# Mixture stages and chunk stage written out, start reordered, weighting of the second mixture moved

### What is the reference?

```python
def block0(x):
    xn = layernorm(x)
    s = softmax_attention(xn @ w_qkv + b_qkv, heads=16) @ w_proj + b_proj   # head size 8
    w, i = top_k(softmax(xn @ router_w), 2)
    y = (gelu(xn @ w1[e]) * (xn @ v1[e])) @ w2[e]                           # F = 352
    return x + s * silu(sum_k(w[k] * y[i[k]]) + bias)

def block1(x):
    xn = layernorm(x)
    q, k, v = xn @ Wq.T, xn @ Wk.T, xn @ Wv.T
    kv = cumsum(einsum('blhd,blhe->blhde', k, v), axis=1)
    y = einsum('blhd,blhde->blhe', q, kv)
    s = per_head(L @ L.T, y) @ Wc.T                                         # L lower triangular
    w, i = top_k(softmax(xn @ Wr + br), 2);  w = w / sum(w)
    h = gelu(xn @ Wi[e] + bi[e]) * sigmoid(xn @ Wg[e] + bg[e])              # F = 512
    y = layernorm(xn + h @ Wo[e] + bo[e]) * gamma[e] + beta[e]
    return x + s * silu(sum_k(w[k] * y[i[k]]))
```

### What does the change do?

- The mixtures' loops on every engine and the chunk loop are written out; the attention's loop stays.
- Start: x comes in three parts, four loads that the setup doesn't read are issued later, the first projection moves from the seventh sequence to the fourth, zeroing moves between engines, and the choice of experts of block 0 is spread between the row maxima of attention step -2 (with totals and positions in step -1). Within attention the high and low halves, their stores and the group loads change places; filler matmuls are dropped in steps 1 to 28 and 14 are added at step 0.
- Chunk stage: chunk 0 is computed ahead of the routing, the positions go to bank 0, the output product stands behind the projection, VectorE takes the outer product 30, GpSimd takes 3, fillers go from 24 to 14, and the first weights of the second mixture are loaded at the seventh step.
- Second mixture: each row carries its weight, and ScalarE scales the rows before they are scattered. The last combination then adds two rows, and its product with the attention is taken by VectorE instead of GpSimd.

The core of the diff; mechanical replacements of `Fori` by `range` are shown once.

```diff
-            for m in range(0, 4):
-                step(m, m, 0, lambda n, m=m: 0 <= m + n < TOK_TILES)
...
+        def chunk_steps(eng, step, first=0):
+            for m in range(first, TOK_TILES + 3):
                 step(m, m, 0, lambda n, m=m: 0 <= m + n < TOK_TILES)
         def load_output(eng, b, n):
...
-        N_A, N_B = 8, 8
+        N_A, N_B = 4, 12
+        X_PARTS = ((0, 2), (2, 4), (4, SEQS))
...
+            sp.wait_ge(vaug_const, 1)
+            sp.dma_start(q_halves[:, :, 24:32, :].rearrange("b h r c -> (b h) (r c)"),
+                         vaug.rearrange("p a t h r -> p (a t h r)")).then_inc(ld_b, 16)
+            sp.dma_start(wproj[:, :], w_proj).then_inc(ld_b, 16)
+            sp.dma_start(bproj_bc[:, :], b_proj.partition_broadcast(P)).then_inc(ld_b, 16)
+            sp.dma_start(fbias_bc[:, :], ffn_bias.partition_broadcast(P)).then_inc(ld_b, 16)
+            sp.dma_start(br_bc[:, :], br.partition_broadcast(P)).then_inc(ld_b, 16)
             for n, w in enumerate((Wq, Wk, Wv, Wc)):
                 sp.dma_start(w4[:, n, :], w).then_inc(ld_b, 16)
             sp.dma_start(ltri[:, :], Ltri.rearrange("h e f -> (h e) f")).then_inc(ld_b, 16)
...
             def attend(u, g, b, now):
+                if now.load:
+                    load_group(u, g, b if g == 0 else b + 1)
+                if now.low:
+                    max_rows(u + 1, (g + 1) % 2, (g + 1) % GROUPS)
                 if now.halves:
                     store_halves(b + 2)
-                if now.low:
-                    max_rows(u + 1, (g + 1) % 2, (g + 1) % GROUPS)
-                if now.load:
-                    load_group(u, g, b if g == 0 else b + 1)
             store_halves(0)
...
+                if m == 6:
+                    expert_loads(1, first=True)
             sp.wait_ge(xlo_set[1], 2)
             chunk_head(load_chunk)
             sp.wait_ge(xlo_set[1], SEQS)
             chunk_steps(sp, load_chunk)
-            expert_loads(1, first=True)
             expert_loads(1)
             load_outputs(1)
             for b in range(SEQS):
...
             def diagonal_weights():
                 pool.wait_ge(ld_b, 16 * N_B)
                 pool.tensor_copy(ldiag[:, :, :], spread(ltri[:, :], 1, [P, HEADS, HD])).then_inc(pool_con, 1)
-                pool.wait_ge(pool_con, 20)
-                keep(kmask[:, :], [[32, 4]], 25, -1)
+                pool.wait_ge(pool_con, 21)
                 keep(ldiag[:, :, :], [[-HD, HEADS], [-1, HD]], 0, 1)
...
             def norm_and_scatter(L):
                 if L == 0:
-                    pool.wait_ge(slots_zero, 32)
+                    pool.wait_ge(slots_zero, 2 * N_SLOT)
                 else:
                     pool.wait_ge(xn_set[1], SEQS)
-                    for m in (0, 1, 2):
+                    for m in range(4):
                         outer(m)
                 for n in range(2):
...
+                    pool.tensor_copy(xn[:, :, D + 1:DX], wsel[:, :, n:n + 1]).then_inc(row_set, 1)
+                    pool.wait_ge(row_set, 4 * L + 2 * n + 2)
                     for t in range(TOK_TILES):
                         c = 2 * t + n
                         m = (n * TOK_TILES + t) // 4 * 2 + 4
-                        if L == 1 and t % 4 == 2 and m < TOK_TILES:
+                        if L == 1 and t % 4 == 2 and m < TOK_TILES - 2:
                             outer(m)
                         pool.indirect_dma_start(
                             out=slots_x[L], out_offset=bass.IndirectOffsetOnAxis(ap=pos[:, c:c + 1], axis=0),
...
             experts(0)
             for b in range(SEQS + 1):
-                if b < SEQS:
+                if 1 <= b < SEQS:
                     gated(0, b)
                 if b >= 1:
                     token_root(1, b - 1)
             norm_and_scatter(1)
             experts(1)
...
                 for b in range(SEQS):
-                    if L == 0 and b == 4:
+                    if L == 0 and b == 2:
                         columns()
-                    if L == 0 and b == 6:
-                        pe.wait_ge(setup_ev, 1)
+                    if L == 0 and b == 3:
+                        pe.wait_ge(setup_ev, 2)
                         project(1, 0, 7)
                         project(0, 0, 6)
...
                 if L == 1:
-                    chunk_head(chunk, -1)
-                    for _ in range(24):
+                    chunk_head(chunk, -1, 1)
+                    for _ in range(14):
                         pe.matmul(ps[:, 3, :], wq_hi[:, 0, :], xT_hi[:, 0, :], start=True, stop=True)
             def totals(L, bank):
...
+                        pe.wait_ge(vaug_set, 1)
+                        for _ in range(14):
+                            keep_busy(u)
...
-                if isinstance(u, int):
+                if isinstance(u, int) and (u < 1 or u > 28):
...
-                if now(-3):
-                    pe.wait_ge(y1T_set, m - 2)
-                    if now(0):
-                        pe.wait_ge(qT_set, m + 1)
-                    pe.matmul(ps[:, 5, P:2 * P], y1T[:, (s - 3) % 2, :], wcomb[:, :], start=True, stop=True
-                              ).then_inc(out1_mm, 1)
                 if now(3):
                     r = (s + 3) % 4
...
                     pe.matmul(bank, xs[:, r, 0, :], w[0], start=True, stop=False)
                     pe.matmul(bank, xs[:, r, 0, :], w[1], start=False, stop=False)
                     pe.matmul(bank, xs[:, r, 1, :], w[0], start=False, stop=True).then_inc(qkv_mm, 1)
+                if now(-3):
+                    pe.wait_ge(y1T_set, m - 2)
+                    if now(0):
+                        pe.wait_ge(qT_set, m + 1)
+                    pe.matmul(ps[:, 5, P:2 * P], y1T[:, (s - 3) % 2, :], wcomb[:, :], start=True, stop=True
+                              ).then_inc(out1_mm, 1)
                 if now(0):
                     if s % 2 == 0:
...
+                        if L == 1 and f < 2 and not first:
+                            weighted(i - 2, r, (2 * f, 2 * f + 1))
+                        if L == 1 and last and f == 3:
+                            weighted(i - 1, 1 - r, range(4))
+                def weighted(i, r, part):
+                    act.wait_ge(y_set[1], i + 1)
+                    for q in part:
+                        act.activation(ysb[:, r, q, :], ysb[:, r, q, :], copy_f, scale=wnow[:, r, q:q + 1]
+                                       ).then_inc(rows_weighted, 1)
                 high_rows(0, 0)
                 tile(0, 0, 0, first=True)
                 tile(1, 1, 0, first=True)
-                with act.Fori(1, TILES // 2) as k:
+                for k in range(1, TILES // 2):
...
-            def first_rows(L, b):
-                r = b % 2
-                act.wait_ge(gathered[b % 4], 64 * L + 32 * (b // 4 + 1))
-                if b >= 2:
-                    act.wait_ge(silu_set[L], b - 1)
-                for q in range(QT):
-                    ins = act.activation(zg[:, r, q, :], yg[:, b % 4, 0, q, :], copy_f,
-                                         scale=wsel[:, b * QT + q, 0:1])
-                ins.then_inc(z_first, 1)
             def normed(L, b):
...
+                if b == 4:
+                    act.wait_ge(setup_ev, 2)
+                    high_half(0, 0, 7)
+                    high_half(0, 1, 6)
                 if b >= 1:
                     high_tokens(0, b - 1)
-                if b == 7:
-                    act.wait_ge(setup_ev, 1)
-                    high_half(0, 0, 7)
-                    high_half(0, 1, 6)
-            act.wait_ge(setup_ev, 2)
-            for g in range(GROUPS):
-                act.activation(Ks[:, g, :], krows[:, :].to_broadcast([P, SEQ]), copy_f).then_inc(ks_const, 1)
             exponentials(0)
-            act.wait_ge(slots_zero, 16)
+            act.wait_ge(slots_zero, N_SLOT)
             act.wait_ge(vaug_const, 2)
             steps(act, attend)
...
+            def first_candidates(L):
+                dve.wait_ge(z_set[L], 1)
+                link(dve.scalar_tensor_tensor(pick[:, :, :], logits[:, :, :], 0.0, spread(key8[:, :], 1, S3),
+                                              ALU.is_ge, ALU.mult))
+            def second_candidates():
+                link(dve.tensor_reduce(top[:, :, 1], elog[:, :, :], AX, ALU.max))
+                link(dve.tensor_tensor(pick[:, :, :], elog[:, :, :], spread(top[:, :, 1], 2, S3), ALU.is_ge))
+                link(dve.tensor_tensor(pick[:, :, :], pick[:, :, :], spread(key8[:, :], 1, S3), ALU.mult))
+            def choice(k):
+                link(dve.tensor_reduce(kmax[:, :], pick[:, :, :], AX, ALU.max))
+                link(dve.tensor_tensor(hot[:, :, k, :], pick[:, :, :], spread(kmax[:, :], 2, S3), ALU.is_equal))
+            def first_out(L):
                 dve.wait_ge(e_set[L], 1)
-                link(dve.tensor_reduce(esum[:, :], elog[:, :, :], AX, ALU.add))
-                for k in range(2):
```

(147 more changed lines are left out.)

141 lines of the change are left out of this document (69 added, 72 removed).

### What does the profiler show before the change?

One profiled execution on the slowest core, in us unless ns is written; L12 is line 12 of the kernel. 1 busy time (PEld: TensorE's weight loads), 2 busy tenths in 40 slices (PEclk: granted clock), 3 DMA queues, 4 the chain that ended last, 5 costly groups with the idle time before them and its releaser, 6 DMA issues.

```text
span 1135.2 us, 21081 instructions
## 1 busy us (share of the span) xinstructions
PE 981.6 (86%) x5622; PEld 637.3 (56%) x5624; DVE 861.7 (76%) x1872; ACT 612.8 (54%) x1186; POOL 587.2 (52%) x631
## 2 busy tenths in 40 slices
PE   4689999999999999989999927899888999999920
PEld 3533343343434344378888817655557888888810
DVE  7577799898889999245555547799874989999946
ACT  5225688786878878733333316133325655666614
POOL 6248333433444440025555546387871767777754
PEclk9999899998999999999999965799998999999965
DMA  9774425344353531236666551122243666776535
GB/s 296 262 242 151 139 83 147 126 136 154 107 185 108 162 137 56 84 104 202 194 198 196 165 141 45 37 67 68 72 146 120 186 208 195 212 216 206 174 97 157
DMA packets 121871, 169.75 MB, mean 150 GB/s; under 512 B 18561, under 2 KB 82402, under 8 KB 118626
## 3 DMA queue, kind: packets, MB, share of 16 engines
q1 hardware_dynamic: 96706, 110.94, 33.6%
q0 software_dynamic: 16672, 54.08, 13.7%
q10 hardware_dynamic: 8448, 4.20, 1.4%
HBM read 106.71 MB, written 63.76 MB: 150 GB/s over the span
## 4 chain that ended last, share of the span: by engine, by line
PE 67%; DVE 8%; issue 6%; POOL 5%; DMA 5%; ACT 5%; SPq 2%; ACTq 0%; DVEq 0%; POOLq 0%
PE ps L1103 12%; PE ps L1002 12%; PE ps L1148 10%; PE ps L321 6%; PE ps L323 6%; PE ps L322 6%; PE ps L1008 4%; POOL slots_x L788 3%; DMA stage<-in_L_ffn_bo 3%; PE ps L1121 2%; ACT stage L1277 2%; PE ps L1046 2%; PE ps L1203 2%; PE ps L1092 1%; POOL token_y L829 1%
## 5 line engine op out<-in xcount | busy, mean ns | idle before, releaser
L1602 DVE TENSOR_REDUCE nmax<-ps 128x1 f32<-128x512 f32 x512 | 323.3, 682 | 37.2 <-PE ps L1008 36.1
L1277 ACT ACTIVATE stage<-ps 128x512 f32<-128x512 f32 x512 | 274.3, 594 | 71.0 <-PE ps L1002 64.3
L829 POOL DMA_INDIRECT token_y<-stage,ids_now x184 | 191.8, 1042 | 127.8 <-DVE stage L1657 56.4
L1008 PE MATMUL ps<-stage,stage 32*128 32x512 f32 x512 | 192.6, 528 | 14.9 <-DVE nmax L1602 7.6
L1002 PE MATMUL ps<-stage,stage 32*128 32x512 f32 x512 | 175.8, 502 | 14.8 <-ACT stage L1277 13.5
L1148 PEld LDWEIGHTS ps<-stage,stage 128*128 128x128 f32 (+1 forms) x1288 | 165.0, 191 | 13.2 <-DVE stage L1721 1.5
L1148 PE MATMUL ps<-stage,stage 128*128 128x128 f32 (+1 forms) x1288 | 170.8, 276 | 1.0 <-DVE stage L1721 0.9
L1002 PEld LDWEIGHTS ps<-stage,stage 32*128 32x128 f32 x512 | 71.4, 190 | 171.7 <-ACT stage L1277 145.5
L788 POOL DMA_INDIRECT slots_x<-xn,pos x128 | 137.4, 1074 | 53.0 <-issue 36.8
L1103 PE MATMUL ps<-stage,stage 128*32 128x512 f32 x1024 | 145.4, 642 | 0.0
L321 PE MATMUL ps<-stage,stage 128*128 128x512 f32 x322 | 140.8, 437 | 3.6 <-issue 3.6
(11 more groups left out here) (222 smaller groups left out, 1547.3 us busy)
## 6 DMA issues: line engine op xcount, KB each, us to landing
stage<-halves_w SPq DMA_DIRECT2D x23, 1024.0 KB, 7.2
stage<-halves_w SPq DMA_DIRECT2D x23, 704.0 KB, 4.7
stage<-slots_x SPq DMA_DIRECT2D x46, 260.0 KB, 2.8
stage<-q_halves SPq DMA_DIRECT2D x32, 256.0 KB
halves_w<-stage POOLq DMA_DIRECT2D x16, 512.0 KB
k_halves<-stage SPq DMA_DIRECT2D x24, 256.0 KB, 3.8
q_halves<-stage SPq DMA_DIRECT2D x24, 256.0 KB, 3.2
stage<-k_halves SPq DMA_DIRECT2D x128, 48.0 KB
```

Of the source, the lines that this page charges most:

```text
L829: pool.indirect_dma_start(out=token_y, out_offset=bass.IndirectOffsetOnAxis(ap=ids_now[:, r, q:q + 1], axis=0), in_=ysb[:, r, q, :], in_of ...
L1008: pe.matmul(ps[:, (0, 1, 7)[bank_of(i)], :], head_rows(Qs, g2, j2)[:, t * P:(t + 1) * P], head_rows(Ks, g2, j2), start=True, stop=True).th ...
L1277: act.activation(probs[:, t % 2, j, :], ps[:, 2 + bank_of(i), :], ACT.Exp, scale=SCALE).then_inc(exp_set, 1)
L1602: dve.tensor_reduce(nmax[:, g % 2, at:at + 1], ps[:, (0, 1, 7)[bank_of(i)], :], AX, ALU.max, negate=True).then_inc(max_set, 1)
```

### How fast was the old version?

| | us |
|---|---|
| median of 3 executions | 1137.13 (1133.95 to 1148.72) |
| the profiled execution, its own time | 1137.18 |
| its span in the trace | 1135.2 |
| TensorE busy | 981.6 (86%) |
| VectorE busy | 861.7 (76%) |
| ScalarE busy | 612.8 (54%) |
| GpSimd busy | 587.2 (52%) |

### What happened to the run time?

Run time went down by 3.0%.

The changed kernel takes 1100.45 us (median of 10 executions, 1097.6 to 1108.57), the kernel before 1136.47 us (median of 10, 1128.22 to 1149.18). The ratio is 0.9704, with a 95% interval of 0.967 to 0.9739: 3.0% or 34 us faster. The profiled execution took 1102.5 us, its span is 1100.7 us.

What follows compares the result with a forecast made beforehand. The prediction took different engines to bound the kernel in turn: TensorE in the mixtures, GpSimd's scatter at the chunk stage's end. Gains of 9 + 2 + 4 + 6 = 21 us gave 1116 us, range 1098 to 1132 us.

Steps and rivals of the forecast that it cites:

- The attention keeps its loop and its pace of TensorE: Attention: its loop stays and TensorE's pace is unchanged; no gain was counted for it in the sum.
- The start, 9 us: Kernel start: choice of experts and a bias load no longer delay the first row maximum and setup; 9 of 13.6 us.
- The mixtures, 2 us for writing out their loops: Both mixtures: TensorE is busy 48.76 to 50.00 of 50 us, so written-out loops fill only small gaps, 2 us.
- The chunk stage and the first combination, 4 us: Chunk stage, ended by GpSimd's scatter: 2 us from one product and fillers fewer, less new waits and copies; 2 us from early weights.
- The end, 6 us for three VectorE passes a sequence in place of the old work: Last combination: three 0.61 us passes save 1 us for each of 8 sequences; less later weighting of the last tile, 6 us.
- The way to end slower: Second mixture: scaling and two added VectorE copies cost 2 us for each of 23 tiles, 46 us, giving 1162 us; slower by over 2%: 0.04.

### Why was the prediction right in its direction and range, and where its sum was wrong?

1116 us was forecast, in a range of 1098 to 1132 us, and 1100.45 us was measured. The direction and the range hold; the gain of 34 to 36 us was put at 21, and it came largely from a place that the sum had left out. A time within 2% had been given 0.50 and a gain of over 2%, which came, 0.46. That the range still held is due in part to its width and to errors of opposite sign: 9 us counted for the start did not arrive, and 20 us in the attention were not counted.

**The main cause.** Two things carry most of the gain. One is the attention, 20.4 us shorter in the two profiled executions. The part of it that was shown by itself is the new order in the step that takes the next projection: put alone into the kernel before, it made it 0.94% (11 us; interval 7 to 15 us) faster, with an attention 8.7 us shorter, and putting the old order back into the changed kernel cost it 15.4 us in the medians. Of these 15.4 us the one profiled execution, the fastest, explains 4.6; the rest is unexplained. (The edit also let the DMA queue's stores and loads change places; the two were not tried apart.) The other is the last combination with its weighting moved into the mixture: 45.0 us from the last normalised row to the end became 32.1, and with the old combination put back the changed kernel took 1111.88 us, 11.4 us more.

**"The attention keeps its loop and its pace of TensorE": this step failed.** It had been read from a stretch with TensorE busy for 47.64 of 50 us, as if little could be had in it. Three things were missed.
- The order. In the projection step ScalarE waited for the projection and took its high half out of PSUM before the exponential that TensorE needed, and TensorE stood idle for 0.91 and 0.83 us, in every fourth step. Moving the halves behind that exponential makes four steps 47.8 us long instead of 48.6, 4.6 us over the whole attention.
- The clock. The granted clock falls from 2.4 to 1.2 GHz for 10.2 us at 126.7 and 276.9 us before, each time in the latter half of a projection step, at about 4 us each; and the eight products that take 0.99 us at full clock took 1.86 us until about 106 us, 20 us into the attention. In the changed kernel the attention begins at full clock and has one stretch of 6.8 us at half clock, in its second step. The clock makes about 13 of the 20.4 us. A changed kernel with the old order and no such stretch took 379.1 us for the attention, 17.7 us less than before: 10.8 us in the first four steps and 4.1 us in steps 12 to 15, where the kernel before was at half clock, 2.2 us through fewer fillers, and 0.6 us in the rest. From the 14.9 us of clock goes what the changed kernel's own stretch costs, 1.9 us (376.4 against 374.5 us without one). With the old order three of four profiled kernels had falls of the clock that began in step 2 or later, all in projection steps; with the new order none of four had. Of the nine falls inside the attention in these kernels, eight began 0.3 to 0.6 us behind the end of a pause of TensorE of 0.5 to 0.9 us, but most such pauses brought none. That the pauses bring the falls about is argued from this; why one kernel with the old order had none is open.
- Fewer fillers. From the start of step 24 to that of step 28 it took 47.8 us before and 45.6 us without the fillers that were dropped in steps 25 to 28: 2.2 us. Steps 1 to 24 run in the hardware loop, where neither kernel had any.

That a busy TensorE is what brings the full clock is also what the Trainium skill says (TensorE: Matmul & The Clock Gate, Part 1: The HAM clock gate): half rate is the default state, and activity releases it. The trace agrees at the start, where the same matmuls took twice as long until the attention was under way. The same section says that the moment varies between runs of one kernel. No run here shows that, since one execution of each kernel was profiled; two kernels with the same new start and no fillers, one with the new order of the attention and one with the old, had the full clock from 82.0 and from 101.2 us.

**The start, 9 us: mis-sized.** These were to come from moving the choice of experts and a bias load off the chain of waits. The choice left the front of the chain, and the first row maximum came 9.5 us earlier (40.3 instead of 49.8 us), but only 5 us arrived at the attention: without the 14 fillers it began at 80.5 and 80.6 us in two kernels, against 85.7 and 85.2 us in two with the old start. The choice's work stands in the chain between the maxima instead. The 14 filler matmuls ahead of the attention then took 5.4 us, and the start gained nothing in the end (85.8 us). The sum had no term for them. Whether they earn their time is not settled: 1100.45 us with them and 1109.7 us without, with intervals that touch (0.967 to 0.9739 and 0.9705 to 0.9856), and in the kernel before they gained nothing (ratio 1.0022, 0.9987 to 1.0057), since the first four attention steps got 4.8 us shorter but began 7.7 us later.

**The mixtures, 2 us for writing out their loops: right in size.** The first mixture didn't gain from being written out: 168.2 to 168.3 us in three kernels with loops, 168.6 to 168.7 us in four without; the 171.5 us of the profiled changed kernel begin with 6.1 us at half clock, the end of a stretch of 10.2 us. The second took 241.4 to 242.8 us in three kernels with loops and 238.2 to 242.1 us in five without, 2.2 us less in the mean. The waits of TensorE for a late bias row of the next expert, 5.7 and 3.2 us before, shrank to 0.6 us. No run separated the loops from the other edits of this stage.

**The chunk stage and the first combination, 4 us: about right.** 190.1 to 190.9 us became 186.7 to 188.0 us. GpSimd still sets the end, as was said, with 64 stores of 1.14 us and the outer products between them. Its parts, the bank of the positions and the early weights among them, were not tried one by one.

**The end, 6 us for three VectorE passes a sequence in place of the old work: right mechanism, mis-sized by half.** Three passes of 0.69 us (0.61 had been taken) did replace the old work, and additions follow at 1.7 us a sequence instead of 2.25: 4 us in all. The sum left out two other terms of 4 us each, and 0.7 us fell away before the last scatter: from the last scatter's landing to the first addition 13.0 us became 8.9, as ScalarE's table for silu is loaded while the rows are still gathered, and neither ScalarE's scaling nor GpSimd's product stands in front of the first addition; and from the last addition to the end 6.7 us became 2.7. The last transfer ended at 1130.8 us before, 4.4 us ahead of the end, and at 1100.0 us after, 0.8 us ahead of it. GpSimd fills the 4.4 us: its last product ended at 1127.4 us, and its drain, the last instruction of its program, ran until 1135.0 us.

```profile
L69 POOLq DRAIN  x1: 9188/9188/9188, 1125.8 to 1125.8; - x1
```

In all four profiled kernels with the product on GpSimd the drain ended 0.2 us before the program, and in all four with it on VectorE 17.7 us before. So the product's place costs twice: in the additions, and at the end.

**The way to end slower.** It was feared that the scaling of the rows would delay the second mixture, by up to 46 us. It cost nothing that can be seen: 239.2 us without it, 238.2 to 242.1 us with it. From 950 to 1000 us ScalarE went from 30 to 35 us busy, VectorE from 46 to 47, and TensorE from 49 to 50.

### What carries over to other kernels?

A stage whose TensorE is busy for 95% is not at its limit: look for the one step in four that is longer than the others, and for what stands in the queue of the engine that feeds TensorE ahead of the piece it waits for. Read the length of the same matmul group along the trace, since a change may be worth more through the clock than through the work it saves. And where the sum of a prediction leaves out a stage because only the order of its work changes, price that order too. At the end of a program look at which engine finishes last, also after the last transfer: late work on an engine with a long drain is paid with that drain.

### What did the hardware show that had not been expected?

- The clock in the first 110 us differs between kernels with nearly the same work there. With the 14 fillers it was full from 81.1 us in the changed kernel, but in the profiled execution with the old combination it fell again at 86.4 us for 23.9 us. Where the profile has no record of the clock it shows it as full: in the kernel before, its slices up to 106 us say full speed, while the matmuls took twice their later time.
- GpSimd's product of two 128x512 tiles took 1547 ns in the mean, VectorE's 685 ns. The Trainium skill (GPSIMD Engine Reference, § 4.1 Engine selection) puts such work at about twice the time on GpSimd; the trace agrees, with 2.3 times. Five of the eight products took 1.26 to 1.31 us, 1.9 times VectorE's; three took 1.97 to 2.03 us, each with a whole VectorE addition of 0.68 us beside it.
- A VectorE addition of 0.68 us took 1.73 us before, while the last such product ran on GpSimd; it ended 0.55 us after it. The same page (§ 1 Specifications) says that the two share their interfaces to SBUF and get in each other's way when VectorE has two inputs there; the trace agrees, and with the product on VectorE all eight additions took 0.68 or 0.69 us.
- GpSimd's drain at the end of its program ended 7.6 us behind its last work in all eight profiled kernels, whether that was a product (four kernels, drain of 9.2 us) or an indirect store (four, 11.4 us). The other engines' drains took 1.2 us or less.
